# A graph layer's start: the fourth block of node factors by transposes, and three smaller moves of order

## The edit

`DIRECT` goes from 4 to 3, so the fourth half (h = 3, the fourth 512 columns of `x`) takes its node factors from transposes of the node matmul, and its eight small matmuls go. The second tile's quarters 2 and 3 are issued at steps 5 and 6 where they were at 6 and 7, and the small matmuls of half 1 go behind them. SyncE waits for the fourth quarter of W2 to land before it requests the third half of `x`, `b` and `adj`. ScalarE casts the third quarter of W2, which VectorE cast before.

```diff
-DIRECT = 4
+DIRECT = 3
...
-    node_of.update({4: 0, 7: 1, 15: 2, 22: 3})
-    direct_of = {8 * h - 3: h for h in range(1, DIRECT)}
+    node_of.update({4: 0, 8: 1, 15: 2})
+    direct_of = {7: 1, 13: 2}
...
-            if q < 2:
+            if q < 3:
                 engine.wait_ge(w2_hi_done, q + 1)
             else:
-                engine.wait_ge(w2_hi_dve, q - 1)
+                engine.wait_ge(w2_hi_dve, 1)
...
             load_x(1)
+            sp.wait_ge(w2_in[3], 16)
             load_x(2)
...
-            for q in range(2):
+            for q in range(3):
 
                 act.wait_ge(w2_in[q], 16)
...
-                if q >= 2:
+                if q == 3:
                     dve.wait_ge(w2_in[q], 16)
                     nc.vector.tensor_copy(w2_hi[:, w], w2_sb[:, w]).then_inc(w2_hi_dve, 1)
...
-            node_lo_of.update({taken(7) + 1: 0, taken(10) + 1: 1, taken(17) + 1: 2, taken(24) + 1: 3})
-            direct_at = {burst_at(4 * h - 4) + 1: h for h in range(1, DIRECT)}
+            node_lo_of.update({taken(7) + 1: 0, taken(10) + 1: 1, taken(17) + 1: 2})
+            direct_at = {burst_at(1) + 1: 1, burst_at(4) + 1: 2}
...
             def step_d(j):
                 if j in (2, 3):
                     products(0, j)
-                elif j >= 6:
+                elif j in (5, 6):
+                    products(1, j - 3)
+                elif j >= 8:
                     products(j // 2 - 2, 2 + j % 2)
+                if j in direct_of:
+                    make_direct(direct_of[j])
                 if j in node_of:
                     make_node(node_of[j])
-                if j in direct_of:
-                    make_direct(direct_of[j])
```

More of the change, by code:

```diff
@@ L205, in graph_norm_kernel @@
         node_bank = [bank[6], bank[1], bank[7]]
-        direct_bank = [bank[0], bank[0], bank[7], bank[7]]
+        direct_bank = [bank[0], bank[0], bank[7]]
         turned = [bank[2], bank[3]]
@@ L299, in bank_no @@
         def bank_no(tile, q):
-            step = 2 * tile + q + (2 if q >= 2 and tile > 0 else 0)
-            taken_before = {3: 1, 4: 2, 5: 2}.get(step, max(0, step - 4))
+            step = 2 * tile + q + (min(tile, 2) if q >= 2 else 0)
+            taken_before = {3: 1, 4: 2, 5: 2, 6: 3, 7: 4}.get(step, max(0, step - 4))
             return min(step + 1, 2 * TILES) + taken_before + (q >= 2)
@@ L800, in make_direct @@
                 wait_x_hi(pe, HT * (h + 1))
-                if h >= 3:
-                    pe.wait_ge(nT_hi_done, h)
-                    pe.wait_ge(nT_lo_done, h)
                 for i in range(HT):
```

## The program it belongs to

```python
node = h @ W1                              # 8192 x 16
hw = einsum('nc,kcf->nkf', h, W2)          # 8192 x 16 x 128
x = einsum('nk,nkf->nf', node, hw)         # "mix" in the kernel
x = adj @ x
x = x + node @ b
x = layernorm(h + relu(x))                 # h is the layer's input
```

## Baseline

| what | us |
|---|---|
| median of 3 runs (lowest to highest) | 912.89 (911.44 to 912.93) |
| profiled execution | 911.84, span 910.1 |
| TensorE matmul busy (share of span) | 900.5 (99%) |
| VectorE busy | 854.8 (94%) |
| ScalarE busy | 724.9 (80%) |
| GpSimd busy | 261.9 (29%) |
| chain that ended last, by engine | PE 94%, VectorE 3%, ScalarE 1%, issue 1% |

### Its profile

How to read it: one execution, slowest core, us unless ns; L and a number is a source line. 1 busy time by engine, 2 the same in 40 slices (tenths; PEclk the granted TensorE clock), 3 DMA queues, 4 the chain that set the end, 5 groups by cost and what they waited for, 6 DMA issues and landing times.

```text
span 910.1 us, 12958 instructions
## 1 busy us (share of the span) xinstructions
PE 900.5 (99%) x4009; PEld 739.9 (81%) x4009; DVE 854.8 (94%) x1410; ACT 724.9 (80%) x1261; POOL 261.9 (29%) x258
## 2 busy tenths in 40 slices
PE   8999999999999999999999999999999999999997
PEld 6877888888888888888888888888888888888886
DVE  7999999999899999999999999999999999999997
ACT  7888888888877777777778777777788788788785
POOL 5876426343544444442233323230000000000000
PEclk9999999999999999999999999999999999999999
DMA  8355778777777777778787877789999999999992
GB/s 327 113 196 185 253 301 336 301 283 289 282 292 293 294 288 285 293 285 316 267 314 271 313 270 295 278 320 414 397 374 406 391 402 405 404 403 405 409 400 89
DMA packets 44852, 283.04 MB, mean 311 GB/s; under 512 B 4976, under 2 KB 5488, under 8 KB 12016
## 3 DMA queue, kind: packets, MB, share of 16 engines
q1 hardware_dynamic: 42336, 278.09, 78.8%
q10 hardware_dynamic: 2448, 4.13, 1.2%
HBM read 278.00 MB, written 4.19 MB: 310 GB/s over the span
## 4 chain that ended last, share of the span: by engine, by line
PE 94%; DVE 3%; issue 1%; ACT 1%; DMA 0%; SPq 0%; DVEq 0%; ACTq 0%
PE bank L879 25%; PE bank L881 25%; PE bank L884 25%; PE bank L839 6%; PE bank L843 6%; PE bank L840 6%; DVE part L613 1%; PE bank L936 1%; PE bank L793 1%; DVE lo_ring L559 1%; ACT hi_ring L468 0%; PE bank L924 0%; DMA acc_sb<-W 0%; DVE mix_raw L627 0%; DVE nT L594 0%
## 5 line engine op out<-in xcount | busy, mean ns | idle before, releaser
L559 DVE TENSOR_TENSOR lo_ring<-a_ring,hi_ring 128x1024 fp32r<-128x1024 f32 x512 | 612.3, 1235 | 36.8 <-ACT hi_ring L468 35.3
L468 ACT CAST hi_ring<-a_ring 128x1024 fp32r<-128x1024 f32 x512 | 532.1, 1058 | 137.8 <-PE bank L884 137.3
L879 PE MATMUL bank<-hi_ring,mix_lo 128*128 128x512 f32 x1018 | 397.7, 391 | 0.0
L881 PE MATMUL bank<-hi_ring,mix_hi 128*128 128x512 f32 x1018 | 396.2, 389 | 0.0
L884 PE MATMUL bank<-lo_ring,mix_hi 128*128 128x512 f32 x1018 | 313.5, 389 | 0.0
L884 PEld LDWEIGHTS bank<-lo_ring,mix_hi 128*128 128x128 f32 x1018 | 191.1, 188 | 40.0
L881 PEld LDWEIGHTS bank<-hi_ring,mix_hi 128*128 128x128 f32 x1018 | 191.1, 188 | 39.2
L879 PEld LDWEIGHTS bank<-hi_ring,mix_lo 128*128 128x128 f32 x1018 | 191.1, 188 | 39.1
L378 POOL TENSOR_TENSOR scaled<-scaled 128x512 f32<-128x512 f32 x64 | 83.2, 1300 | 335.0 <-DVE lo_ring L559 327.0
L449 ACT ACTIVATE scaled<-bank,node 128x128 f32<-128x128 f32 x512 | 146.0, 371 | 12.5 <-PE bank L843 11.8
L613 DVE SCALAR_TENSOR_TENSOR part<-bank,node,part 128x128 f32<-128x128 f32 x384 | 104.9, 342 | 1.3 <-PE bank L843 1.3
(11 more groups left out here) (63 smaller groups left out, 277.2 us busy)
## 6 DMA issues: line engine op xcount, KB each, us to landing
a_ring<-adj SPq DMA_DIRECT2D x256, 1024.0 KB, 5.2
x_blk<-x_rows SPq DMA_DIRECT2D x16, 256.0 KB, 5.4
xT<-x_cols SPq DMA_DIRECT2D x15, 256.0 KB, 5.0
out<-o_sb ACTq DMA_DIRECT2D x15, 256.0 KB, 7.3
acc_sb<-W SPq DMA_DIRECT2D x4, 256.0 KB, 4.4
acc_sb<-first SPq DMA_DIRECT2D x1, 320.0 KB, 2.9
out<-o_sb ACTq DMA_DIRECT2D x1, 128.0 KB, 2.0
acc_sb<-b SPq DMA_DIRECT2D x1, 64.0 KB, 5.0
```

What stands on the lines that cost most here:

```text
L468: nc.scalar.copy(hi_ring[:, x % RING], a_ring[:, i % AR, 2 * (x % 2):2 * (x % 2) + 2]).then_inc(hi_done, 1)
L559: nc.vector.tensor_tensor(lo_ring[:, x % RING], a_ring[:, i % AR, 2 * (x % 2):2 * (x % 2) + 2], hi_ring[:, x % RING], ALU.subtract).then_i ...
L879: nc.tensor.matmul(sums, mix_lo[:, slot(t + n)], hi_ring[:, s, n], start=(x == begin[u] and n == 0), stop=False)
L881: nc.tensor.matmul(sums, mix_hi[:, slot(t + n)], hi_ring[:, s, n], start=False, stop=False)
```

## Measured

The kernel needs nearly the same time, 0.17% more.

The changed kernel took 914.87 us, the median of 22 runs (913.0 to 915.95), against 913.1 us for the kernel before, also 22 runs (911.3 to 914.48) beside them. The ratio is 1.0017, 95% interval 1.0010 to 1.0024: a small loss, but outside the noise, and outside the forecast range. The profiled execution took 913.54 us with a span of 911.8; before it was 911.84 with 910.1. So the two traces differ by 1.7 us of span, as much as the medians. Nearly all of it is there when the first pair of `adj` starts, at 29.39 us against 27.75. The granted clock of the trace before was 1.00 up to 895 us; the stretch from there to the end reads 0.92.

The account below looks back on a forecast made before the run. The prediction took TensorE to bound the kernel, busy 900.5 of 910.1 us, with the change acting in the first 100 us. Gains of 0.9 + 0.4 + 0.2 = 1.5 us gave 911.4 us, range 910.0 to 913.1.

Parts of the forecast that it names:

- The second tile: First 100 us: third quarter issued ahead of the small matmuls, VectorE starts about 1 us sooner; 0.9 us gained.
- The fourth half: Eight small matmuls, 0.8 us, go; VectorE's four transposes, 1.34 us, fit its pauses; half handed back, 0.4 us gained.
- The held requests and the cast: At the start: should do little, as VectorE saves one short cast and the stream is not awaited; 0.2 us gained.
- The other side as the prediction put it: ScalarE's wait for transposes before casting adj, plus 1.34 us, on the chain, start gaining nothing: about 915 us; slower 0.12.

## Afterwards

### Why the prediction was wrong

**The main cause.** The change put the node matmul of half 1 (the second 512 columns of `x`) one step later. The kernel took 914.87 us against 913.1, where 1.5 us less had been forecast. ScalarE's cast of its result follows it in step, VectorE's subtraction for the same factors does not, and VectorE works its list in order. So it stood 1.90 us in front of that subtraction, the fourth tile's sums behind it came late, and TensorE paused 1.63 us near 25 us. With the subtraction alone moved behind those sums the kernel took 912.26 us, 0.9998 of the kernel before beside it, and with the node matmul alone put back 912.41, or 1.0001, where the changed kernel stood at 1.0017. With the fourth half on small matmuls again, moving the subtraction took the time from 914.31 to 912.04 us side by side. The Trainium skill, page "Perfetto Trace Analysis", section "Tensor Engine Instruction (MATMUL, LD_WEIGHTS)", says that VectorE and ScalarE take instructions strictly first in, first out; the trace agrees, with nothing of VectorE's later work run in those 1.90 us.

**The pause costs more than its length.** Three profiles have this pause. In two of them, of the changed kernel without the held requests and of the changed kernel with the fourth half on small matmuls, the granted clock fell to 0.50 behind it, the 1.2 GHz level, for some 3 us. That cost 1.57 us more in the first of the two, compared with the changed kernel's own trace, where the same pause was followed by a clock of 1.00. The Trainium skill, page "TensorE: Matmul & The Clock Gate", section "What's actually happening", says that TensorE's clock is set by how busy the engine has been recently; the traces agree in that the clock fell behind a pause, though not behind every one. The run times fit: of 42 runs of these three kernels 22 took over 914.5 us, of 44 runs of the four kernels without the pause none took over 913.72. The mean granted clock of each run goes the same way: it was below 0.998 in 19 of the 42, 10 of them runs of the changed kernel itself, and in none of the 44. Where in those runs of the changed kernel the clock fell is argued, since its one profile shows no fall.

**The second tile: "VectorE starts about 1 us sooner and most of these 1.18 us should go", 0.9 us gained.** This is the step that failed. The forecast was that VectorE, freed of its wait of 0.96 us for this tile's third quarter, would run its whole list sooner, so that TensorE's two later pauses for VectorE, 0.69 and 0.49 us, would mostly go. Its first half held: the second tile's sums started with no wait, and with the subtraction moved TensorE has no pause for VectorE's sums between 20 and 30 us. But the forecast took VectorE's list behind that point as free of new waits, and in the changed kernel a wait of 1.90 us stood there, with a pause of 1.63 us in place of the two. It did not mention the node matmul that the diff moves, nor ask who reads its result and when. The slack could be read from the trace before: ScalarE's cast ended at 21.90 us (21.29 and 0.61) and the subtraction started at 22.82, 0.9 us later. In the trace after VectorE was ready for the subtraction at 22.53, 0.3 us sooner, and the cast ended at 24.39 (23.74 and 0.65), 2.5 us later. Both eat the slack, the later cast nearly all of it.

**The fourth half: 0.8 us of matmuls go, half handed back.** Something was to be handed back, and all of it was. TensorE paused 1.16, 0.51 and 0.17 us there and after, 1.84 together, where it had paused 0.74 and 0.20, 0.94 together: 0.90 us more against 0.81 saved. The forecast put the transposes into VectorE's idle time close by, 2.2 us in the trace before. That time lay behind the transposes, not ahead of them, and the tile's sums next in VectorE's list were late for TensorE at once. With the small matmuls back the kernel took 914.31 with the wait and 912.04 without it, against 914.16 to 914.87 and 912.26 with transposes: no difference that can be measured.

**The held requests and the cast: 0.2 us gained.** Without the hold the time was 914.16 us, ratio 1.0023 (1.0014 to 1.0032), as with it: no gain from it shows. At the start the cast on ScalarE looks worse than forecast, by one trace with it and one without, both with the clock up: ScalarE waited 1.00 us for the third quarter of W2 to land and cast it before the first scaling, and TensorE stood 1.52 us, then began the second tile at 8.69; with the cast on VectorE it began at 8.01. In time the two could not be told apart (912.26 and 912.15 us).

**The other side as the prediction put it**, ScalarE waiting for the transposes, did occur (1.08 us of idle ahead of its cast at 51.85) but was not what lost the time: the kernel without transposes was no quicker. The range ended at 913.1 because it held nothing for a wait that the change itself would create in another engine's list, nor for the clock.

**What is left open.** Without the wait the change was worth about 0.2 us (0.9998, interval 0.9989 to 1.0007, from 1.0 us gained to 0.6 lost), not the 1.5 us forecast. So mending the failed step would not have made the forecast right. In two traces without the wait, and with the clock up from the start as in the trace before, the first pair of `adj` came at 27.46 us (the third quarter cast on ScalarE) and 27.27 (on VectorE), against 27.75 in the trace before with as many matmuls ahead of it: 0.3 and 0.5 us of the 0.9 counted. The first stood 1.52 us for ScalarE's first scaling, where the trace before has 0.58; the second stood 0.60 us for VectorE's sums at the second tile's third quarter, where a few tenths had been forecast. The traces show the fourth half cancelling, and a start that differs between traces by more than the parts in question: the second tile began at 8.35 us in the trace before, at 9.37 in the one after, and at 9.49, 8.69 and 9.00 in three others with the same order of work at the start. How often each kernel starts at the 1.2 GHz level is not on record, and how the rest splits was not settled.

### What to carry to other kernels

When an instruction moves in one engine's order, list who reads its result and where each reader stands in its own list; a reader whose place is written down separately does not move along, and everything behind it waits. Read the slack between the producer's end and the reader's start in the trace before, and take off both what the producer loses and what the reader gains. And look where idle time on a busy engine lies before counting on it: here the 2.2 us lay just behind the transposes, behind the work that TensorE waited for, and saved nothing.

### What the runs showed of the hardware

In two profiles of three with the same pause of TensorE, 1.63 us, the granted clock fell to 0.50 behind it. So this pause cost its own length in one trace and 1.57 us more in another. The spread of the times fits that: 913.0 to 915.95 us in the changed kernel, 911.78 to 913.72 with the subtraction moved and the pause gone.

At the very start the column of the granted clock cannot be taken as it stands. In the trace after, the first matmuls of 512 columns follow each other at 0.43 us, the distance they have behind the pause where the column reads 0.50:

```profile
7.78 0.63 PE L836 MATMUL bank<-w_hi,xT_hi 128*128 128x512 f32 x1
8.21 0.63 PE L837 MATMUL bank<-w_hi,xT_lo 128*128 128x512 f32 x1
8.63 0.63 PE L840 MATMUL bank<-w_lo,xT_hi 128*128 128x512 f32 x1
```

yet the stretch they lie in reads 1.00:

```profile
5.00:10.00 5.00, 4.89 (x17) 3.73 (x17) 3.98 (x9) 3.35 (x10) 0.00 (x0) 1.00 0.64 200
```

From 9.68 on they are 0.23 us apart. In the trace of the kernel with the subtraction moved the column reads 1.00 from the start too, and matmuls lie 0.43 us apart until about 12 us. For the start the distance between equal matmuls is the safer reading.
